# Whole float32 products in place of split single-pass products, in a fused attention and feed-forward layer

## Chip, core and metric

One core of one Trainium2 chip. The metric is the device time of one execution in microseconds (us). TensorE (PE) multiplies, VectorE (DVE), ScalarE (ACT) and GpSimd (POOL) work on elements, SyncE (SP) issues DMAs.

## What is computed

Eight sequences of 512 tokens with 256 features, one pre-norm layer: block-local attention (blocks of 128 tokens, squared relu instead of softmax), then a feed-forward part with ternary weights and 704 hidden units. Everything is float32. Cut to what matters:

```python
def attn(x, w_attn, w_o):                     # W = 128, w = T // W blocks
    q, k, v = jnp.split(x @ w_attn.T, 3, axis=-1)
    q = q / W
    ...                                       # bk2, bv2: the block before and the block itself
    sim = jnp.einsum('bwie,bwje->bwij', bq, bk2)
    sim = jnp.where(keep[None], sim, 0.0)
    attn = jnp.square(jax.nn.relu(sim))
    out = jnp.einsum('bwij,bwje->bwie', attn, bv2)
    return out.reshape(Bn, Tn, Dn) @ w_o.T

def ffn(x, w1, w2, w3):                       # q(w): clip(round(w / mean|w|), -1, 1)
    hidden = jax.nn.sigmoid(x @ q(w1).T) * (x @ q(w2).T)
    return hidden @ q(w3).T

x = x + attn(layernorm(x), w_attn, w_o)
x = x + ffn(layernorm(x), w1, w2, w3)
```

## The kernel before

All engines run at once, each with its own list of instructions; semaphores order them. All eight sequences stay in SBUF (`xs`). Weights are prepared first: the product of the query and key weights (`m_hi`, `m_lo`) and that of the value and output weights (`wvo_hi`, `wvo_lo`), each by `compose` (line 406) in whole float32; and the ternary weights `w12T` and `w3T`, which TensorE turns (`turn_ternary`) and ScalarE drains (`drain_ternary`).

For one sequence the attention part is: `turn` transposes the normalised x (8 transposes), `z_products` multiplies it by the composed query and key matrix, `u_products` by the composed value and output matrix, `scores` multiplies x by z in seven of the 128x128 blocks (computed as four pieces of 256 columns), `mask` and `squares` make the attention weights `at`, and `attend` multiplies them by u. `add_attention` adds the result to x. Then x is normalised again and transposed (8 transposes, `x2T`), `up` multiplies it by `w12T` in six steps n (five with two banks, one for the 64-row tails of both weights), `gates` is the sigmoid, `hidden` the product, and `down` multiplies hidden by `w3T` into two banks.

A product in this kernel is a sum of single-pass products of type float32r. Its operand is stored twice: rounded (`hi`, a ScalarE copy) and as the rest (`lo`, a subtraction on VectorE from the PSUM bank, or on GpSimd for hidden and `at`). Where both sides are split, `three` (line 288) issues high x high, high x low and low x high; where the weights are ternary, and so exact, `up` (line 348) and `down` (line 369) issue two. For the 64 tail rows, high and low halves are stacked in one 128-row tile `tail_st`, so one pass does both.

`step(a, f)` puts attention of sequence a and feed-forward of sequence f = a - 1 side by side; step 1 is written out, a loop does 2 to 6, step 7 is written out, and the last sequence's feed-forward follows alone. The order of TensorE's work in a step is by hand:

```python
z_products(a); up(f, 0); u_products(a); up(f, 1); up(f, 2); scores(a)
up(f, 3); up(f, 4); attend(a); down(f, 0); up(f, 5)
turn(a + 1, XT, ...); down(f, 1); down(f, 2); down(f, 3)
down(f, 4, ...)       # in pieces, with the two halves of turn(a, X2T, ...) between them
down(f, 5)
```

Attention's products and transposes go through two banks in turn (`a_bank`), which VectorE frees (`a_drained`) after the low half has been taken; `up` has two pairs of banks, freed by `hidden`; `down` has two.

Of the kernel before, what the change touches and what calls it, by code (L numbers as in the profile page):

```python
# [23 lines left out]
P = 128  # L24
# [19 lines left out]
FIRST_HIGHS = {(0, XT): 0, (0, ZT): 2, (0, UV): 4, (1, XT): 6, (1, ZT): 8, (1, UV): 10, (0, X2T): 12}  # L44
# [11 lines left out]


def highs_of(b, stage, last):

    if isinstance(b, int) and (b, stage) in FIRST_HIGHS:  # L60
        return FIRST_HIGHS[b, stage]
    if stage == XT:
        return b * 8 - 2
    if stage == X2T:
        return b * 8 + (6 if isinstance(b, int) and b == last else 8)
    return b * 8 + 2 + 2 * stage


def build(nc, x, w_attn, w_o, w1, w2, w3, out):
# [16 lines left out]
    with ExitStack() as ctx:  # L86
# [16 lines left out]
        m_hi, m_lo = sb("m_hi", [P, KD, D], F32R), sb("m_lo", [P, KD, D], F32R)  # L103
        wvo_hi, wvo_lo = sb("wvo_hi", [P, KD, D], F32R), sb("wvo_lo", [P, KD, D], F32R)
# [3 lines left out]
        w12T = sb("w12T", [P, KD, NCH, P], F32R)  # L108
        w3T = sb("w3T", [P, HC + 1, D], F32R)
# [15 lines left out]
        xT_hi, xT_lo = sb("xT_hi", [P, KD, T], F32R), sb("xT_lo", [P, KD, T], F32R)  # L125
        x2T_hi, x2T_lo = sb("x2T_hi", [P, KD, T], F32R), sb("x2T_lo", [P, KD, T], F32R)
        z_hi, z_lo = sb("z_hi", [P, KD, T], F32R), sb("z_lo", [P, KD, T], F32R)
        u_hi, u_lo = sb("u_hi", [P, NB, D], F32R), sb("u_lo", [P, NB, D], F32R)
        sc_pos = sb("sc_pos", [P, 2, 512])
        sc_sq = sb("sc_sq", [P, 2, 512])  # L130
        at_hi, at_lo = sb("at_hi", [P, 2, 512], F32R), sb("at_lo", [P, 2, 512], F32R)
        gate = sb("gate", [P, 2, T])
        hid = sb("hid", [P, 2, T])
        hid_hi, hid_lo = sb("hid_hi", [P, HC, T], F32R), sb("hid_lo", [P, HC, T], F32R)
# [14 lines left out]
        comp_hi, comp_done = sem("comp_hi"), sem("comp_done")  # L149
# [5 lines left out]
        prep_full, prep_drained = sem("prep_full"), sem("prep_drained")  # L155
# [5 lines left out]
        a_hi = sem("a_hi")  # L161
        a_drained = sem("a_drained")
        sq_ready, at_hi_ready, at_lo_ready = sem("sq_ready"), sem("at_hi_ready"), sem("at_lo_ready")
        up_full, gate_ready = sem("up_full"), sem("gate_ready")
        hid_ready = sem("hid_ready")
        hid_hi_ready, hid_lo_ready, hid_lo_last = sem("hid_hi_ready"), sem("hid_lo_ready"), sem("hid_lo_last")
# [42 lines left out]
        def xT_of(b):  # L209

            return (x2T_hi, x2T_lo) if isinstance(b, int) and b == 0 else (xT_hi, xT_lo)

        def low_of(n):

            if n < HC:
                return hid_lo[:, n, :], hid[:, n % 2, :], hid_hi[:, n, :]
            return tail_st[0:TAIL, :], hid[0:TAIL, n % 2, :], tail_hi[0:TAIL, :]
# [39 lines left out]
        def _(pe):  # L257
# [30 lines left out]
            def three(out_ap, terms):  # L288

                n = len(terms) * 3  # L290
                at = 0
                for lh, ll, rh, rl in terms:
                    for l, r in ((lh, rh), (lh, rl), (ll, rh)):
                        last = pe.matmul(out_ap, l, r, start=(at == 0), stop=(at == n - 1))  # L294
                        at += 1
                return last

            def z_products(b):

                x_hi, x_lo = xT_of(b)  # L300
                for m in range(KD):
                    bk = a_take(b, ZT, m, need=XT)
                    ms = slice(m * P, (m + 1) * P)
                    three(bk[:, :], [(m_hi[:, k, ms], m_lo[:, k, ms], x_hi[:, k, :], x_lo[:, k, :])
                                     for k in range(KD)]).then_inc(a_full, 1)

            def u_products(b):
                x_hi, x_lo = xT_of(b)
                for h in range(2):
                    bk = a_take(b, UV, h)  # L310
                    for j in (2 * h, 2 * h + 1):
                        js = slice(j * P, (j + 1) * P)
                        last = three(bk[:, (j % 2) * D:(j % 2 + 1) * D],
                                     [(x_hi[:, k, js], x_lo[:, k, js], wvo_hi[:, k, :], wvo_lo[:, k, :])
                                      for k in range(KD)])
                    last.then_inc(a_full, 1)

            def scores(b):
                x_hi, x_lo = xT_of(b)


                for h, parts in enumerate(([(0, 0, 0), (1, P, 2 * P)], [(3, 2 * P, 0), (2, 2 * P, 2 * P)])):
                    bk = a_take(b, SC, h, need=ZT)
                    for j, q0, c0 in parts:
                        js, qs = slice(j * P, (j + 1) * P), slice(q0, q0 + 2 * P)
                        last = three(bk[:, c0:c0 + 2 * P],
                                     [(x_hi[:, k, js], x_lo[:, k, js], z_hi[:, k, qs], z_lo[:, k, qs])
                                      for k in range(KD)])
                    last.then_inc(a_full, 1)
# [5 lines left out]
            def attend(b):  # L335
                for h in range(2):

                    bk = a_take(b, YA, h, need=UV)
                    pe.wait_ge(at_lo_ready, b * 2 + h + 1)
                    for i in (2 * h, 2 * h + 1):  # L340
                        terms = []
                        for j in ([i - 1] if i else []) + [i]:
                            g, c = AT[(j, i)]
                            terms.append((at_hi[:, g, c:c + P], at_lo[:, g, c:c + P], u_hi[:, j, :], u_lo[:, j, :]))
                        last = three(bk[:, (i % 2) * D:(i % 2 + 1) * D], terms)
                    last.then_inc(a_full, 1)

            def up(b, n):
# [11 lines left out]
                for g, c in enumerate(chunks):  # L360
                    at = 0
                    for k in range(KD):
                        for part in (x2T_hi, x2T_lo):
                            last = pe.matmul(up_bank[n % 2][g][:, :], w12T[:, k, c, :], part[:, k, :],  # L364
                                             start=(at == 0), stop=(at == 2 * KD - 1))
                            at += 1
                last.then_inc(up_full, 1)

            def down(b, n, tokens=range(NB)):

                if isinstance(b, int) and b == B - 1 and n >= NU - 2:

                    pe.wait_ge(hid_lo_last, n - (NU - 2) + 1)
                else:
                    pe.wait_ge(hid_lo_ready, b * NU + n + 1)
                if n == HC:

                    pe.wait_ge(hid_hi_ready, b * (NU + 1) + NU + 1)
                for j in tokens:
# [80 lines left out]
            def step(a, f, ahead, begun=False):  # L460
# [19 lines left out]
                if begun:  # L480

                    pe.wait_ge(prep_drained, N_FILLS)
                down(f, 0)
# [34 lines left out]
        def _(act):  # L518
            def high_pair(b, stage, dst, halves=range(2)):

                for h in halves:
                    act.wait_ge(a_full, turn_of(b, stage, B - 1) + h + 1)
                    act.activation(dst(h), bank_of(b, stage, h)[:, :], ACT.Copy).then_inc(a_hi, 1)  # L523

            def x_high(b):
                high_pair(b, XT, lambda k: xT_of(b)[0][:, k, :])

            def z_high(b):
                high_pair(b, ZT, lambda m: z_hi[:, m, :])

            def u_high(b, halves=range(2)):
                high_pair(b, UV, lambda h: u_hi[:, 2 * h:2 * h + 2, :].rearrange("p j d -> p (j d)"), halves)

            def x2_high(b):
                high_pair(b, X2T, lambda k: x2T_hi[:, k, :])

            def squares(b, h):
# [3 lines left out]
                if not (isinstance(b, int) and b == 0):  # L541

                    act.wait_ge(at_lo_ready, b * 2 + h - 1)
                act.activation(sc_sq[:, h, cols], sc_pos[:, h, cols], ACT.Square, scale=1.0 / WINDOW).then_inc(sq_ready, 1)
                act.activation(at_hi[:, h, cols], sc_pos[:, h, cols], ACT.Square, scale=1.0 / WINDOW).then_inc(at_hi_ready, 1)  # L545
# [13 lines left out]
            def hid_high(b, n):  # L559
                act.wait_ge(hid_ready, b * NU + n + 1)  # L560
                if n < HC:
                    act.activation(hid_hi[:, n, :], hid[:, n % 2, :], ACT.Copy).then_inc(hid_hi_ready, 1)  # L562
                else:
                    act.activation(tail_hi[0:TAIL, :], hid[0:TAIL, n % 2, :], ACT.Copy).then_inc(hid_hi_ready, 1)

            def tail_stack(b):

                act.activation(tail_st[TAIL:P, :], hid[0:TAIL, HC % 2, :], ACT.Copy).then_inc(hid_hi_ready, 1)

            def drain_ternary(ns):  # L570
                for n in ns:
                    act.wait_ge(prep_full, n + 1)
                    lo, hi = fill_range(n)
# [386 lines left out]
```

## Time and profile before

| | us |
|---|---|
| median of 3 runs | 252.26 |
| lowest and highest run | 250.58, 252.41 |
| span of the profiled execution | 249.0 |
| TensorE busy with matmuls | 241.9 |
| VectorE busy | 169.3 |
| ScalarE busy | 126.8 |
| GpSimd busy | 117.1 |

The span goes from the first to the last instruction of one profiled execution; the measured runs include what lies around it. Matmuls are pipelined: a record of one lasts longer than the distance to the next, so TensorE's busy time is not the sum of its records.

### The profile page before, as it was taken

Reading aid. Unit: us, or ns where it says so; the run is one execution under the profiler, and the core shown is the slowest. Engines: PE = TensorE matmul, PEld = TensorE weight load, DVE = VectorE, ACT = ScalarE, POOL = GpSimd, SP = SyncE. Lnnn points to the kernel's source line nnn. Section 1 sums busy time; section 2 is a strip of 40 time slices with the busy share of each in tenths; the row PEclk is TensorE's granted clock in tenths of the full one; section 3 lists DMA queues with packets and bytes.
Section 4 is the critical chain, followed back from the end, with each engine's and each line's share of the span. In section 5 each row is a group of like instructions: output and inputs, shape, how many; then the busy total and the mean of one; then the engine's idle time right before and its main releaser. Section 6 shows DMA issues by size and latency. Waiting matters only on the chain.

```text
span 249.0 us, 4807 instructions
## 1 busy us (share of the span) xinstructions
PE 241.9 (97%) x1594; PEld 217.8 (87%) x1594; DVE 169.3 (68%) x376; ACT 126.8 (51%) x226; POOL 117.1 (47%) x132
## 2 busy tenths in 40 slices
PE   7899989999999999999999999999999999999994
PEld 6789877899888988899888988899888998899884
DVE  3689997677684966777684966767684974457353
ACT  2576476645437534645446534546356444644460
POOL 2622794673067704574067613475057622565250
PEclk9999999999999999999999999999999999999999
DMA  7963450000200010000200001000200002000202
GB/s 224 345 200 106 149 170 1 1 3 1 84 3 0 1 65 21 0 0 0 84 0 0 0 33 51 0 0 0 84 0 0 0 3 81 0 3 0 84 3 84
DMA packets 11307, 11.75 MB, mean 47 GB/s; under 512 B 416, under 2 KB 11040, under 8 KB 11296
## 3 DMA queue, kind: packets, MB, share of 16 engines
q1 hardware_dynamic: 10480, 10.81, 13.5%
q10 hardware_dynamic: 816, 0.79, 0.9%
q8 instruction: 7, 0.11, 0.2%
q14 instruction: 4, 0.03, 0.0%
HBM read 7.41 MB, written 4.19 MB: 47 GB/s over the span
## 4 chain that ended last, share of the span: by engine, by line
PE 89%; DVE 4%; DMA 2%; ACT 1%; issue 1%; POOL 1%; SPq 0%; POOLq 0%
PE up L364 33%; PE a_bank L294 33%; PE d_bank L387 16%; PE a_bank L285 4%; DMA wat<-in_L_attn_w_attn_dram 2%; PE d_bank L410 2%; DVE z_lo L687 1%; DVE above L778 1%; DVE below L778 1%; ACT x2T_hi L523 1%; POOL rstd L859 1%; DVE x2T_lo L687 1%; ACT w12T L576 0%; PE up L285 0%; PE d_bank L402 0%
## 5 line engine op out<-in xcount | busy, mean ns | idle before, releaser
L874 POOL TENSOR_TENSOR hid_lo<-hid,hid_hi 128x512 fp32r<-128x512 f32 x39 | 50.9, 1305 | 95.0 <-ACT hid_hi L562 95.0
L364 PE MATMUL up<-x2T_hi,w12T 128*128 128x512 f32 x176 | 69.7, 396 | 0.8 <-ACT w12T L576 0.6
L364 PE MATMUL up<-x2T_lo,w12T 128*128 128x512 f32 x176 | 69.6, 396 | 0.0
L739 DVE TENSOR_TENSOR hid<-up,gate 128x512 f32<-128x512 f32 (+1 forms) x48 | 33.0, 687 | 45.7 <-ACT gate L553 45.4
L562 ACT ACTIVATE hid_hi<-hid 128x512 fp32r<-128x512 f32 x40 | 25.2, 630 | 31.5 <-DVE hid L739 31.5
L387 PE MATMUL d_bank<-w3T,hid_hi 128*128 128x256 f32 x160 | 40.7, 291 | 0.0
L364 PEld LDWEIGHTS up<-x2T_hi,w12T 128*128 128x128 f32 x176 | 33.1, 188 | 8.0 <-ACT w12T L576 0.8
L364 PEld LDWEIGHTS up<-x2T_lo,w12T 128*128 128x128 f32 x176 | 33.0, 188 | 7.0
L387 PE MATMUL d_bank<-w3T,hid_lo 128*128 128x256 f32 x160 | 39.1, 281 | 0.0
L553 ACT ACTIVATE gate<-up 128x512 f32<-128x512 f32 x40 | 23.5, 587 | 19.7 <-PE up L364 19.6
L681 DVE TENSOR_SCALAR xn<-xs,mv,rstd 128x256 f32 (+1 forms) x64 | 29.2, 507 | 2.1 <-POOL rstd L859 1.3
L387 PEld LDWEIGHTS d_bank<-w3T,hid_hi 128*128 128x128 f32 x160 | 30.2, 189 | 0.1
L387 PEld LDWEIGHTS d_bank<-w3T,hid_lo 128*128 128x128 f32 x160 | 30.2, 189 | 0.1
L669 DVE BATCH_NORM_STATS2 stats<-xs 128x6 f32 (+1 forms) x64 | 23.3, 415 | 4.2 <-DMA xs<-in_L_attn_x_dram 3.0
L881 POOL TENSOR_TENSOR at_lo<-sc_sq,at_hi 128x512 fp32r<-128x512 f32 (+1 forms) x16 | 19.3, 1227 | 8.2 <-ACT at_hi L545 8.1
L859 POOL TENSOR_TENSOR rstd<-veps,neg_half 128x2 f32<-128x2 f32 (+1 forms) x25 | 20.6, 824 | 2.1
L523 ACT ACTIVATE z_hi<-a_bank 128x512 fp32r<-128x512 f32 x16 | 9.6, 597 | 16.1 <-PE a_bank L294 16.1
L687 DVE TENSOR_TENSOR x2T_lo<-a_bank,x2T_hi 128x512 fp32r<-128x512 f32 x16 | 10.9, 690 | 9.3 <-ACT x2T_hi L523 9.3
L294 PE MATMUL a_bank<-u_hi,at_hi 128*128 128x256 f32 x56 | 16.0, 286 | 0.4 <-DVE z_lo L687 0.4
L294 PE MATMUL a_bank<-wvo_hi,xT_hi 128*128 128x256 f32 x56 | 15.8, 283 | 0.0
L294 PE MATMUL a_bank<-z_hi,xT_hi 128*128 128x256 f32 x56 | 15.8, 283 | 0.0
L294 PE MATMUL a_bank<-z_hi,xT_lo 128*128 128x256 f32 x56 | 15.8, 282 | 0.0
(126 smaller groups left out, 513.9 us busy)
## 6 DMA issues: line engine op xcount, KB each, us to landing
xs<-in_L_attn_x_dram SPq DMA_DIRECT2D x7, 512.0 KB, 4.2
out_dram<-xs SPq DMA_DIRECT2D x7, 512.0 KB, 2.9
w_n<-in_L_ffn_w_dram SPq DMA_DIRECT2D x2, 640.0 KB, 5.9
w_n<-in_L_ffn_w_dram SPq DMA_DIRECT2D x1, 704.0 KB, 8.1
wat<-in_L_attn_w_attn_dram SPq DMA_DIRECT2D x1, 512.0 KB, 5.7
out_dram<-xs SPq DMA_DIRECT2D x2, 256.0 KB, 2.2
xs<-in_L_attn_x_dram ACTq DMA_DIRECT2D x1, 256.0 KB, 3.6
xs<-in_L_attn_x_dram SPq DMA_DIRECT2D x1, 256.0 KB, 3.2
```

The costliest lines, as they stand in the source:

```text
L294: last = pe.matmul(out_ap, l, r, start=(at == 0), stop=(at == n - 1))
L364: last = pe.matmul(up_bank[n % 2][g][:, :], w12T[:, k, c, :], part[:, k, :], start=(at == 0), stop=(at == 2 * KD - 1))
L387: last = pe.matmul(d_bank[j // 2][:, (j % 2) * D:(j % 2 + 1) * D], part, w3T[:, n, :], start=(n == 0 and j % 2 == 0 and q == 0), stop=(n = ...
L553: g = act.activation(gate[:, n % 2, :], up_bank[n % 2][0][:, :], ACT.Sigmoid)
L562: act.activation(hid_hi[:, n, :], hid[:, n % 2, :], ACT.Copy).then_inc(hid_hi_ready, 1)
L669: dve.bn_stats(stats[:, j, :], xblk(b, j)).then_inc(stats_done, 1)
L681: dve.tensor_scalar(xn[:, j, :], xblk(b, j), mv[:, j, 0:1], rstd[:, j:j + 1], ALU.subtract, ALU.mult).then_inc(xn_ready, 1)
L687: dve.tensor_tensor(dst, bank_of(b, stage, h)[:, :], hi.bitcast(F32), ALU.subtract).then_inc(a_drained, 1)
L739: dve.tensor_tensor(hid[rows, n % 2, :], up_bank[n % 2][1 if n < HC else 0][rows, :], gate[rows, n % 2, :], ALU.mult).then_inc(hid_ready, 1)
L859: pool.tensor_tensor(rstd[:, blocks], veps[:, blocks], neg_half[:, blocks], ALU.pow).then_inc(rstd_ready, 1)
L874: pool.tensor_tensor(o, i, h.bitcast(F32), ALU.subtract).then_inc(hid_lo_ready, 1)
L881: pool.tensor_tensor(at_lo[:, h, cols], sc_sq[:, h, cols], at_hi[:, h, cols].bitcast(F32), ALU.subtract).then_inc(at_lo_ready, 1)
```

## The change

Every operand is stored once, in plain float32, and every product is one matmul instruction with both operands in float32. Only the 64 tail rows keep their stacked single-pass form, with weights of their own (`w3T_tail`). The rounded copies on ScalarE and the subtractions on GpSimd go, apart from the tail's; the subtractions on VectorE become copies of the bank (`keep`), and the copies of `m` and `wvo` are ScalarE's alone. `hidden` writes a tile of its own for every n. `squares` writes `at` once. The order of products in a step stays.

```diff
-            def three(out_ap, terms):
-
-                n = len(terms) * 3
-                at = 0
-                for lh, ll, rh, rl in terms:
-                    for l, r in ((lh, rh), (lh, rl), (ll, rh)):
-                        last = pe.matmul(out_ap, l, r, start=(at == 0), stop=(at == n - 1))
-                        at += 1
+            def product(out_ap, terms):
+
+                for at_, (l, r) in enumerate(terms):
+                    last = pe.matmul(out_ap, l, r, start=(at_ == 0), stop=(at_ == len(terms) - 1))
                 return last
...
-                    three(bk[:, :], [(m_hi[:, k, ms], m_lo[:, k, ms], x_hi[:, k, :], x_lo[:, k, :])
-                                     for k in range(KD)]).then_inc(a_full, 1)
+                    product(bk[:, :], [(mT[:, k, m * P:(m + 1) * P], xt[:, k, :]) for k in range(KD)]).then_inc(a_full, 1)
...
-                    at = 0
-                    for k in range(KD):
-                        for part in (x2T_hi, x2T_lo):
-                            last = pe.matmul(up_bank[n % 2][g][:, :], w12T[:, k, c, :], part[:, k, :],
-                                             start=(at == 0), stop=(at == 2 * KD - 1))
-                            at += 1
+                    last = product(up_bank[n % 2][g][:, :], [(w12T[:, k, c, :], x2T[:, k, :]) for k in range(KD)])
...
-                    parts = [hid_hi[:, n, js], hid_lo[:, n, js]] if n < HC else [tail_st[:, js]]
-                    for q, part in enumerate(parts):
-
-                        last = pe.matmul(d_bank[j // 2][:, (j % 2) * D:(j % 2 + 1) * D], part, w3T[:, n, :],
-                                         start=(n == 0 and j % 2 == 0 and q == 0), stop=(n == NU - 1 and q == len(parts) - 1),
-                                         skip_group_check=True)
+                    l, r = (hid[:, n, js], w3T[:, n, :]) if n < HC else (tail_st[:, js], w3T_tail[:, :])
+                    last = pe.matmul(d_bank[j // 2][:, (j % 2) * D:(j % 2 + 1) * D], l, r,
+                                     start=(n == 0 and j % 2 == 0), stop=(n == NU - 1), skip_group_check=True)
...
+            def tail_high(b):
+                act.wait_ge(hid_ready, b * NU + NU)
+                if not (isinstance(b, int) and b == 0):
+
+                    act.wait_ge(tail_lo_ready, b)
+                act.activation(tail_hi[0:TAIL, :], tail[0:TAIL, :], ACT.Copy).then_inc(tail_hi_ready, 1)
+                act.activation(tail_st[TAIL:P, :], tail[0:TAIL, :], ACT.Copy).then_inc(tail_copied, 1)
...
-            def low(b, stage, h, hi, dst):
-
-                dve.wait_ge(a_hi, highs_of(b, stage, B - 1) + h + 1)
-                dve.tensor_tensor(dst, bank_of(b, stage, h)[:, :], hi.bitcast(F32), ALU.subtract).then_inc(a_drained, 1)
+            def keep(b, stage, h, dst):
+
+                dve.wait_ge(a_full, turn_of(b, stage, B - 1) + h + 1)
+                dve.tensor_copy(dst, bank_of(b, stage, h)[:, :]).then_inc(a_drained, 1)
...
-            def hid_low(b, n):
-
-                pool.wait_ge(hid_hi_ready, b * (NU + 1) + n + 1)
-                o, i, h = low_of(n)
-                pool.tensor_tensor(o, i, h.bitcast(F32), ALU.subtract).then_inc(hid_lo_ready, 1)
```

## Rows read from the trace of the kernel before

**Rows 1.** The page's part 1 and the view of the cores: busy shares, span, granted clock.
```profile
PE 241.9 (97%) x1594; PEld 217.8 (87%) x1594; DVE 169.3 (68%) x376; ACT 126.8 (51%) x226; POOL 117.1 (47%) x132
...
core 0: 249.0 us, clock 1.000
```

**Rows 2.** Waits of TensorE: line, whom it waited for, total us, times, longest.
```profile
PE up L423 <- POOL ones L887: 1.2, 1, 1.2
PE d_bank L410 <- DMA wat<-in_L_attn_w_attn_dram: 1.1, 1, 1.1
PE up L364 <- ACT w12T L576: 0.6, 1, 0.6
PE a_bank L294 <- DVE z_lo L687: 0.4, 2, 0.2
PE d_bank L410 <- DVE m_lo L755: 0.2, 1, 0.2
PE up L364 <- DVE x2T_lo L687: 0.2, 1, 0.2
```

**Rows 3.** The chain that ended last, one pass of the loop: start us, us, what.
```profile
60.98 2.86 PE a_bank L294 x12
63.84 1.87 PE up L364 x8
65.70 2.84 PE a_bank L294 x24
68.54 3.73 PE up L364 x16
72.27 2.87 PE a_bank L294 x24
...
78.87 2.51 PE a_bank L294 x21
81.38 0.95 PE d_bank L387 x8
82.33 0.93 PE up L364 x4
83.26 0.87 PE a_bank L285 x8
84.13 3.08 PE d_bank L387 x26
87.21 0.44 PE a_bank L285 x4
87.65 0.47 PE d_bank L387 x4
...
88.56 0.71 PE d_bank L387 x6
```

**Rows 4.** TensorE in order of time, prologue: start us, us, what [idle before].
```profile
1.23 4.64 PE L423 MATMUL up<-ones 128*128 128x128 f32 x20 [1.23 <-POOL ones L887]
7.00 1.99 PE L410 MATMUL d_bank<-wat 128*128 128x256 f32 x8 [1.13 <-DMA wat<-in_L_attn_w_attn_dram]
...
10.50 1.97 PE L410 MATMUL d_bank<-woT,wat 128*128 128x256 f32 x8 [0.20 <-DVE m_lo L755]
```

**Rows 5.** Lines 410 and 423: duration ns min/median/max, first and last start us.
```profile
L410 PE MATMUL d_bank<-wat x8: 379/379/483, 7.0 to 8.6; 128*128 128x256 f32 x8
...
L410 PE MATMUL d_bank<-woT,wat x8: 379/379/454, 10.5 to 12.1; 128*128 128x256 f32 x8
...
L423 PE MATMUL up<-ones x20: 421/421/582, 1.2 to 5.4; 128*128 128x128 f32 x20
```

**Rows 6.** Groups by line: loads of down's single passes, busy us, mean ns.
```profile
L387 PEld LDWEIGHTS d_bank<-w3T,hid_lo 128*128 128x128 f32 x160 | 30.2, 189 | 0.1
```

**Rows 7.** Groups by line: the low halves on GpSimd and of z on VectorE.
```profile
L874 POOL TENSOR_TENSOR hid_lo<-hid,hid_hi 128x512 fp32r<-128x512 f32 x39 | 50.9, 1305 | 95.0 <-ACT hid_hi L562 95.0
...
L687 DVE TENSOR_TENSOR z_lo<-a_bank,z_hi 128x512 fp32r<-128x512 f32 x16 | 11.0, 690 | 6.1 <-ACT z_hi L523 6.1
```

More of the change, by code:

```diff
@@ L55, in turn_of @@
     return b * A_USES + 2 + 2 * stage
[L58 to L66, printed above, removed]
 def build(nc, x, w_attn, w_o, w1, w2, w3, out):
@@ L102, in build @@
         w3_n = sb("w3_n", [P, KD, H])
-        m_hi, m_lo = sb("m_hi", [P, KD, D], F32R), sb("m_lo", [P, KD, D], F32R)
-        wvo_hi, wvo_lo = sb("wvo_hi", [P, KD, D], F32R), sb("wvo_lo", [P, KD, D], F32R)
+        mT, wvo = sb("mT", [P, KD, D]), sb("wvo", [P, KD, D])
         above12, below12 = sb("above12", [P, NCH, D], BF16), sb("below12", [P, NCH, D], BF16)
@@ L107, in build @@
         above3, below3 = sb("above3", [P, KD, H3], BF16), sb("below3", [P, KD, H3], BF16)
-        w12T = sb("w12T", [P, KD, NCH, P], F32R)
-        w3T = sb("w3T", [P, HC + 1, D], F32R)
+        w12T = sb("w12T", [P, KD, NCH, P])
+        w3T = sb("w3T", [P, HC, D])
+        w3T_tail = sb("w3T_tail", [P, D], F32R)
         abs_part = sb("abs_part", [P, 3 * PS])
@@ L124, in build @@
         xn1, xn2 = sb("xn1", [P, NB, D]), sb("xn2", [P, NB, D])
[L125 to L128, printed above, removed]
+        xT, x2T = sb("xT", [P, KD, T]), sb("x2T", [P, KD, T])
+        z = sb("z", [P, KD, T])
+        u = sb("u", [P, NB, D])
         sc_pos = sb("sc_pos", [P, 2, 512])
-        sc_sq = sb("sc_sq", [P, 2, 512])
-        at_hi, at_lo = sb("at_hi", [P, 2, 512], F32R), sb("at_lo", [P, 2, 512], F32R)
+        at = sb("at", [P, 2, 512])
         gate = sb("gate", [P, 2, T])
-        hid = sb("hid", [P, 2, T])
-        hid_hi, hid_lo = sb("hid_hi", [P, HC, T], F32R), sb("hid_lo", [P, HC, T], F32R)
+        hid = sb("hid", [P, HC, T])
+        tail = sb("tail", [TAIL, T])
         tail_hi = sb("tail_hi", [TAIL, T], F32R)
@@ L209, in xT_of @@
         def xT_of(b):
[L211 to L217, printed above, removed]
+            return x2T if isinstance(b, int) and b == 0 else xT
         def xblk(b, j, n=1):
@@ L311, in u_products @@
                     for j in (2 * h, 2 * h + 1):
[L312 to L315, printed above, removed]
+                        last = product(bk[:, (j % 2) * D:(j % 2 + 1) * D],
+                                       [(xt[:, k, j * P:(j + 1) * P], wvo[:, k, :]) for k in range(KD)])
                     last.then_inc(a_full, 1)
             def scores(b):
-                x_hi, x_lo = xT_of(b)
+                xt = xT_of(b)
                 for h, parts in enumerate(([(0, 0, 0), (1, P, 2 * P)], [(3, 2 * P, 0), (2, 2 * P, 2 * P)])):
@@ L324, in scores @@
                     for j, q0, c0 in parts:
[L325 to L328, printed above, removed]
+                        last = product(bk[:, c0:c0 + 2 * P],
+                                       [(xt[:, k, j * P:(j + 1) * P], z[:, k, q0:q0 + 2 * P]) for k in range(KD)])
                     last.then_inc(a_full, 1)
@@ L343, in attend @@
                             g, c = AT[(j, i)]
-                            terms.append((at_hi[:, g, c:c + P], at_lo[:, g, c:c + P], u_hi[:, j, :], u_lo[:, j, :]))
-                        last = three(bk[:, (i % 2) * D:(i % 2 + 1) * D], terms)
+                            terms.append((at[:, g, c:c + P], u[:, j, :]))
+                        last = product(bk[:, (i % 2) * D:(i % 2 + 1) * D], terms)
                     last.then_inc(a_full, 1)
@@ L518, in _ @@
         def _(act):
[L519 to L535, printed above, removed]
             def squares(b, h):
@@ L540, in squares @@
                 act.wait_ge(a_drained, turn_of(b, SC, B - 1) + h + 1)
[L541 to L545, printed above, removed]
+                act.activation(at[:, h, cols], sc_pos[:, h, cols], ACT.Square, scale=1.0 / WINDOW).then_inc(at_ready, 1)
             def gates(b, n):
@@ L573, in drain_ternary @@
                     lo, hi = fill_range(n)
+                    if n == N_FILLS - 1:
+                        act.activation(w3T_tail[:, :], FILL_BANKS[n][:, D:2 * D], ACT.Copy).then_inc(tail_weights, 1)
+                        hi -= KD
                     dst = w12T[:, :, :, :].rearrange("p k c q -> p (k c q)") if n < len(FILLS12) else \
@@ L639, in step @@
                 squares(a, 1)
-                for n in (3, 4):
+                for n in (3, 4, 5):
                     gates(f, n)
-                    hid_high(f, n)
-                gates(f, 5)
-                if ahead:
-                    x_high(a + 1)
-                hid_high(f, 5)
-                tail_stack(f)
-                x2_high(a)
+                tail_high(f)
             step(1, 0, True, begun=True)
@@ L654, in _ @@
             last = B - 1
-            for n in range(NU - 1):
+            for n in range(NU):
                 gates(last, n)
-                if n < NU - 2:
-                    hid_high(last, n)
-            gates(last, NU - 1)
-            hid_high(last, NU - 2)
-            hid_high(last, NU - 1)
-            tail_stack(last)
+            tail_high(last)
         @block.vector
@@ L682, in normalise, with x_keep, z_keep, u_keep @@
                                       ALU.subtract, ALU.mult).then_inc(xn_ready, 1)
-            def low(b, stage, h, hi, dst):
-                dve.wait_ge(a_hi, highs_of(b, stage, B - 1) + h + 1)
-                dve.tensor_tensor(dst, bank_of(b, stage, h)[:, :], hi.bitcast(F32), ALU.subtract).then_inc(a_drained, 1)
-            def x_low(b):
+            def keep(b, stage, h, dst):
+                dve.wait_ge(a_full, turn_of(b, stage, B - 1) + h + 1)
+                dve.tensor_copy(dst, bank_of(b, stage, h)[:, :]).then_inc(a_drained, 1)
+            def x_keep(b):
                 for k in range(KD):
-                    low(b, XT, k, xT_of(b)[0][:, k, :], xT_of(b)[1][:, k, :])
-            def z_low(b, chunks=range(KD)):
+                    keep(b, XT, k, xT_of(b)[:, k, :])
+            def z_keep(b, chunks=range(KD)):
                 for m in chunks:
-                    low(b, ZT, m, z_hi[:, m, :], z_lo[:, m, :])
-            def u_low(b, halves=range(2)):
+                    keep(b, ZT, m, z[:, m, :])
+            def u_keep(b, halves=range(2)):
                 for h in halves:
-                    hs = slice(2 * h, 2 * h + 2)
-                    low(b, UV, h, u_hi[:, hs, :].rearrange("p j d -> p (j d)"),
-                        u_lo[:, hs, :].rearrange("p j d -> p (j d)"))
-            def x2_low(b):
+                    keep(b, UV, h, u[:, 2 * h:2 * h + 2, :].rearrange("p j d -> p (j d)"))
+            def x2_keep(b):
                 for k in range(KD):
-                    low(b, X2T, k, x2T_hi[:, k, :], x2T_lo[:, k, :])
+                    keep(b, X2T, k, x2T[:, k, :])
             def mask(b, h):
@@ L731, in hidden @@
                 dve.wait_ge(gate_ready, b * NU + n + 1)
-                if not (isinstance(b, int) and b == 0 and n < 2):
-                    dve.wait_ge(hid_lo_ready, b * NU + n - 1)
-                if n == HC % 2 and not (isinstance(b, int) and b == 0):
-                    dve.wait_ge(hid_hi_ready, b * (NU + 1))
+                if n == HC and not (isinstance(b, int) and b == 0):
+                    dve.wait_ge(tail_copied, b)
+                    dve.wait_ge(tail_lo_ready, b)
+                o = hid[:, n, :] if n < HC else tail[0:TAIL, :]
                 rows = slice(0, P) if n < HC else slice(0, TAIL)
-                dve.tensor_tensor(hid[rows, n % 2, :], up_bank[n % 2][1 if n < HC else 0][rows, :], gate[rows, n % 2, :],
+                dve.tensor_tensor(o, up_bank[n % 2][1 if n < HC else 0][rows, :], gate[rows, n % 2, :],
                                   ALU.mult).then_inc(hid_ready, 1)
@@ L753, in _ @@
                 normalise(0, mv1, rstd1, rstd1_ready, h + 1, xn1, xn1_ready, (2 * h, 2 * h + 1))
-            dve.wait_ge(comp_hi, 1)
-            dve.tensor_tensor(m_lo[:, :, :].rearrange("p k d -> p (k d)"), d_bank[0][:, :],
-                              m_hi[:, :, :].rearrange("p k d -> p (k d)").bitcast(F32), ALU.subtract).then_inc(comp_done, 1)
-            x_low(0)
+            x_keep(0)
             dve.wait_ge(x_loaded, 32)
@@ L778, in compare @@
                 dve.tensor_scalar(out, src, t[:, c:c + 1], None, op).then_inc(ternary_ready, 1)
-            z_low(0, (0,))
+            z_keep(0, (0,))
             thresholds(0, slice(TAIL, P))
-            z_low(0, (1,))
+            z_keep(0, (1,))
             normalise(1, mv1, rstd1, rstd1_ready, 3, xn1, xn1_ready)
-            u_low(0, (0,))
+            u_keep(0, (0,))
             dve.wait_ge(thr_ready, 4)
             compare(above12[:, 0:HC, :], w12_n[:, 0:HC, :], thr, 0, ALU.is_gt)
-            u_low(0, (1,))
-            x_low(1)
+            u_keep(0, (1,))
+            x_keep(1)
             dve.wait_ge(caps_ready, 4)
@@ L802, in _ @@
             normalise(0, mv2, rstd2, rstd2_ready, 2, xn2, xn2_ready, (2, 3))
-            u_low(1)
-            x2_low(0)
+            u_keep(1)
+            x2_keep(0)
             dve.wait_ge(thr_ready, 10)
@@ L831, in step @@
                 if ahead:
-                    x_low(a + 1)
-                x2_low(a)
+                    x_keep(a + 1)
+                x2_keep(a)
                 add_ffn(f)
@@ L842, in _ @@
                 hidden(last, n)
-            for n in (NU - 2, NU - 1):
-                dve.wait_ge(hid_hi_ready, last * (NU + 1) + n + 1)
-                o, i, h = low_of(n)
-                dve.tensor_tensor(o, i, h.bitcast(F32), ALU.subtract).then_inc(hid_lo_last, 1)
             add_ffn(last)
@@ L868, in inv_std2, with tail_low @@
                             slice(2 * h, 2 * h + 2))
-            def hid_low(b, n):
-                pool.wait_ge(hid_hi_ready, b * (NU + 1) + n + 1)
-                o, i, h = low_of(n)
-                pool.tensor_tensor(o, i, h.bitcast(F32), ALU.subtract).then_inc(hid_lo_ready, 1)
-            def at_low(b):
-                for h in range(2):
-                    cols = slice(0, 512) if h == 0 else slice(P, 512)
-                    pool.wait_ge(sq_ready, b * 2 + h + 1)
-                    pool.wait_ge(at_hi_ready, b * 2 + h + 1)
-                    pool.tensor_tensor(at_lo[:, h, cols], sc_sq[:, h, cols], at_hi[:, h, cols].bitcast(F32),
-                                       ALU.subtract).then_inc(at_lo_ready, 1)
+            def tail_low(b):
+                pool.wait_ge(tail_hi_ready, b + 1)
+                pool.tensor_tensor(tail_st[0:TAIL, :], tail[0:TAIL, :], tail_hi[0:TAIL, :].bitcast(F32),
+                                   ALU.subtract).then_inc(tail_lo_ready, 1)
             pool.memset(ident[:, :], 0.0).then_inc(zeroed, 1)
@@ L934, in _ @@
             step(B - 1, B - 2, False)
-            for n in range(NU - 2):
-                hid_low(B - 1, n)
+            tail_low(B - 1)
 _INS = ['L0_attn_x', 'L0_attn_w_attn', 'L0_attn_w_o', 'L0_ffn_w1', 'L0_ffn_w2', 'L0_ffn_w3']
```

77 lines of the change are left out of this document (20 added, 57 removed).

## The prediction

> **What bounds the kernel now.** I read four views. The page's first part shows TensorE busy for 97% of the span, with VectorE at 68%, ScalarE at 51% and GpSimd at 47%; the view of the cores gives the span, 249.0 us, and the granted clock, 1.000 [rows 1]. Busy time alone can mislead, because matmul records overlap, so the second view is what TensorE waited for: 3.7 us in all. Of this 2.3 us lies before the first product (the ones, then the first weights), and 1.4 us in four entries later, all in the prologue [rows 2]. The third view is the chain that ended last. Over one pass of the loop it holds nothing but TensorE: 28.3 us from 60.98 to the end of its last entry, 88.56 + 0.71 = 89.27 [rows 3]. So TensorE's own pace sets the time, and a change of its work goes into the span one for one. Work taken from the other engines is worth nothing beyond those 1.4 us.
>
> The rows of the chain also give the pace at which products really follow each other, which the records' durations don't. A 512-column single pass takes 3.73/16 = 0.233 us. The seven entries with 256 columns hold 24 + 24 + 21 + 8 + 26 + 4 + 6 = 113 passes in 2.84 + 2.87 + 2.51 + 0.95 + 3.08 + 0.47 + 0.71 = 13.43 us: 0.119 us each. The 12 passes of z take 2.86 us, the 44 of up 1.87 + 2 x 3.73 + 0.93 = 10.26 us (the entry of 68.54 stands twice in a step), and the 16 transposes 0.87 + 2 x 0.44 = 1.75 us. That is one step: 28.3 us. The kernel does the work of eight such steps: five passes of the loop, two steps written out, and the rest in the prologue and behind the last step.
>
> **What one whole float32 product costs.** The kernel before already has some: the two compositions of weights at line 410, four 128x256 products each, and each is shown as 8 matmul records. So a product is two records. In the first group the last record starts at 7.00 + 1.99 - 0.379 = 8.61 us; the first took 0.483 instead of the median 0.379 us, so it counts from 7.10; seven steps in 1.51 us are 0.215 us each. In the second group: from 10.575 to 12.09, 0.217 us [rows 4, 5]. I take 0.216, so 0.432 us per 128x256 product against 0.119 for one single pass: 3.64 times. At 2.4 GHz, 256 columns at two cycles each are 0.2133 us, so a record costs two cycles per column and about 3 ns. The ones at line 423 bear this out at the other level: (4.64 - 0.421 - 0.161)/19 = 0.2136 us per 128 columns, two cycles at 1.2 GHz [rows 4, 5]. (The granted clock reads 1.000 over the whole span all the same [rows 1], so a fall to the lower level would have to be read from the pace.)
>
> The trace has no 512-column product in whole float32. Bounds: 4 x 0.2133 = 0.853 us from streaming alone, below; above, four times the single pass of the same size, 4 x 0.233 = 0.933, because that pass itself is 20 ns over its 0.2133. Between them, the same two-cycle record with a fixed 3 ns gives 0.859 and with a proportional one 2 x 0.432 = 0.864. The nearest rows are those of line 410, the same mode; I take 0.862. For the 256-column product the bounds are 0.427 and 4 x 0.119 = 0.475; I take 0.432. The 128x128 loads don't set this pace: they last 0.189 us in down's single passes, and there follow each other every 0.119 us [rows 6].
>
> The Trainium skill (FP8 and Floating Point Precision, TensorE Precision Notes) says that true float32 takes four passes through the array. The trace bears out four times the streaming, not four times the measured pass: 0.432, where the rule on the 0.119 would give 0.475. What the rule makes of the whole time stands among the rivals.
>
> **The sum for one step.** Before, attention's z, u, scores and attend take three passes per product, up takes two, down takes two (its 64-row tail one). After, each is one product:
> - z: 12 passes become 4 products of 512 columns, 2.86 -> 3.45 us.
> - up: 44 passes become 22 products of 512 columns, 10.26 -> 18.96 us.
> - u, scores, attend: 69 passes become 8 + 8 + 7 = 23 products of 256 columns, 8.22 -> 9.94 us.
> - down: 40 passes become 20 products, and 4 single-pass tail products stay, 5.21 -> 8.64 + 0.48 = 9.12 us.
> - 16 transposes stay, 1.75 us.
>
> Together 28.30 -> 43.22 us: 14.92 more. In eight: +119.4 us. So going from three passes to four cycles per column costs little, and from two to four nearly doubles the feed-forward half. This is where most of the time comes from: up alone adds 8 x 8.7 = 69.6 us.
>
> **What it removes.** On ScalarE the rounded copies of hidden, of the four kinds of banks and of the attention weights go; on GpSimd the low halves do (50.9 us of hid_lo alone) [rows 7]. All of it lay under TensorE's work in the loop, so it is worth nothing there. In the prologue the wait on m_lo (0.2 us) goes with m_lo, the two on z_lo (0.4) and those on w12T and x2T_lo (0.8) shrink, as ScalarE is freer and each stretch of TensorE's cover is longer. I take the whole 1.4 us off; none of it is the other bound. Nothing behind the last product changes: addition and store stay.
>
> **What it adds.** VectorE now copies each bank whole, where it subtracted (0.69 us at 128x512 [rows 7]); it no longer waits for ScalarE's copy first, so every bank comes free earlier. Each copy is hidden by the products between its bank's fill and the next user; were that cover gone, eight steps with one copy bare would cost 8 x 0.69 = 5.5 us. The down products wait for hidden itself, which is earlier than before by a copy and a subtraction. The tail's chain (two copies on ScalarE, GpSimd's subtraction of 1.3 us) keeps its length (for the last sequence GpSimd subtracts in VectorE's place, 0.6 us longer) and is hidden by down's n = 1 to 4, 4 x 1.73 us. One more piece in the drain of the last bank of w3 (w3T_tail) lies behind up's longer work. No DMA is changed.
>
> **The time.** 249.0 + 119.4 - 1.4 = 367.0 us of span. The median of the runs, 252.26, stands 3.3 above this execution's span; what lies around the span is not touched, so 370.3 us.
>
> **Rivals.**
> 1. Whole float32 pays the single pass's price four times in a dense stream. If that holds at 512 columns alone (0.933), it is 0.071 x 208 = 14.8 us more: 385 us. If at 256 too (0.475), 0.043 x 344 = 14.8 us on top: 400 us. For it: the single 512-column pass is 9% over its streaming, which may be the reading of the operand. Against: the 256-column pass is 11% over, and line 410 is not. The passes rule of the Trainium skill cited above, taken on measured passes, is this case. Chance 8% for 385, 2% for 400.
> 2. The other side: loads and instructions, not columns, limit the stream, so that a record of whole float32 costs what a single pass does. Then a step is 2 x 26 x 0.233 + 2 x 43 x 0.119 + 0.48 + 1.75 = 24.6 us, 3.7 less, and the time 252.3 - 8 x 3.7 - 1.4 = 221 us, faster. It decides for faster as soon as a record costs under about 0.14 us per 256 columns. For it: weight loads are busy 87% of the span. Against: records of line 410 are 0.216 us apart, with loads no longer than elsewhere. The Trainium skill (Perfetto Trace Analysis, Engine Utilization) has the array at half rate for FP32_LOW_HIGH; read as two ordinary passes, that would be this case. Chance 4%, a quarter of it for a pace near the break-even.
> 3. The clock falls to 1.2 GHz in the new stream: the float32 work doubles. One step at that level costs its 41 us of float32 once more, 411 us in all; the whole stream some 330 more, 700 us. Against: the ones and line 410 are whole float32, and the pace went from the lower level to the higher between them, at 7.00 at the latest. Chance 3%.
> 4. A new wait of TensorE on VectorE's copies at the joint of two steps, with two copies bare, 1.4 us: 8 x 1.4 = 11 more, 381 us. Against: z's 3.45 us lie before up needs x2T. Chance 3%.
>
> **How the numbers follow.** The forecast has 80%, with its own range 364 to 378: below, streaming alone (0.009 x 208 + 0.005 x 344 = 3.6 us less) and the fastest run's distance to the span (1.6 in place of 3.3); above, half of the way to 0.933, 7.4 us. The range given, 363 to 381, takes in rival 4 and leaves out the others, 17%. A measurement of this kernel tells about 1% from no change: faster 3%, same 1%, slower 96%.
>
> **What would show it.** TensorE busy near all of the span; no entry of its waits over 1 us behind the first product; line-364 products two records each, 0.43 us apart; products of attention and down 0.216 us apart; a step of 43.2 us in the chain; GpSimd's 128x512 subtractions gone. I am wrong if 512-column records stand more than 0.44 us apart, if a step holds anything but TensorE, or if a slower clock shows in the records' pace.

## The result, and the profile after

| | before, us | after, us |
|---|---|---|
| median of 4 runs | 251.42 | 366.61 |
| span of the profiled execution | 249.0 | 364.6 |
| TensorE busy | 241.9 | 358.8 |
| one step of the loop | 28.28 | 43.11 |

The ratio is 1.4603, with a 95% interval of 1.4532 to 1.4675: slower, within the range and 3.7 us under the predicted time. Executions of one kernel fall into two groups 1.6 to 1.9 us apart (the kernel before: about 250.5 and 252.4 us), so small differences below are taken within one group.

The busy shares (part 1 of the page of the changed kernel) and what TensorE waited for:

```profile
PE 358.8 (98%) x1378; PEld 238.7 (65%) x1378; DVE 163.6 (45%) x372; ACT 61.9 (17%) x107; POOL 48.6 (13%) x78
```

```profile
PE up L381 <- POOL ones L777: 1.2, 1, 1.2
PE d_bank L368 <- DMA wat<-in_L_attn_w_attn_dram: 0.8, 1, 0.8
PE up L270 <- ACT w12T L514: 0.5, 1, 0.5
```

ScalarE has lost half of its work and GpSimd more than half [rows 1, 7], and it bought almost nothing: TensorE has 216 records fewer and is busy 116.9 us longer. Of the four later waits of before [rows 2] one is left, 0.5 us.

The same stretch of the loop as in [rows 3], in the chain that ended last (start us, us, what):

```profile
75.57 3.43 PE a_bank L270 x8
79.00 3.43 PE up L270 x8
82.43 3.45 PE a_bank L270 x16
85.89 6.87 PE up L270 x16
92.75 3.45 PE a_bank L270 x16
...
103.07 3.02 PE a_bank L270 x14
106.09 1.73 PE d_bank L346 x8
107.82 1.72 PE up L270 x4
109.54 0.88 PE a_bank L264 x8
110.41 5.61 PE d_bank L346 x26
116.03 0.44 PE a_bank L264 x4
116.46 0.87 PE d_bank L346 x4
...
117.77 0.91 PE d_bank L346 x6
118.68 3.43 PE a_bank L270 x8
```

The step is still TensorE's alone, 118.68 - 75.57 = 43.11 us. Every product is two records. The up row of 16 records lasts 6.87 us, so a 512-column record takes 0.429 us and a product 0.859; a 256-column one takes 3.45/16 = 0.216 us, a product 0.431. Entry by entry against [rows 3]: z 2.86 -> 3.43, up 10.26 -> 3.43 + 2 x 6.87 + 1.72 = 18.89, u 2.84 -> 3.45, scores 2.87 -> 3.45, attend 2.51 -> 3.02, the first down 0.95 -> 1.73.

### The profile page after: what moved, and what is told of

Same layout as the page of the kernel before. It is cut to its first block, busy times and chain, and to the rows that moved or that the text cites. A ratio compares the mean times of both kernels' runs of the same rounds, so it can differ in the third digit from the quotient of the medians.

```text
span 364.6 us, 4061 instructions
## 1 busy us (share of the span) xinstructions
PE 358.8 (98%) x1378; PEld 238.7 (65%) x1378; DVE 163.6 (45%) x372; ACT 61.9 (17%) x107; POOL 48.6 (13%) x78
## 4 chain that ended last, share of the span: by engine, by line
PE 97%; DMA 1%; ACT 0%; DVE 0%; SPq 0%; issue 0%
PE up L270 42%; PE a_bank L270 29%; PE d_bank L346 20%; PE a_bank L264 3%; DMA wat<-in_L_attn_w_attn_dram 1%; PE d_bank L368 1%; ACT w12T L514 0%; PE up L361 0%; PE up L360 0%; PE d_bank L264 0%; PE up L264 0%; DVE xs L653 0%; PE d_bank L360 0%; PE d_bank L361 0%; PE d_bank L389 0%; SPq L206 0%
## 5 line engine op out<-in xcount | busy, mean ns | idle before, releaser
L270 PE MATMUL up<-x2T,w12T 128*128 128x512 f32 x352 | 156.2, 593 | 0.5 <-ACT w12T L514 0.5
L270 PEld LDWEIGHTS up<-x2T,w12T 128*128 128x128 f32 x352 | 66.6, 190 | 74.4 <-issue 72.7
L647 DVE TENSOR_TENSOR hid<-up,gate 128x512 f32<-128x512 f32 x40 | 27.7, 691 | 113.3 <-ACT gate L490 113.3
L346 PE MATMUL d_bank<-w3T,hid 128*128 128x256 f32 x320 | 73.8, 379 | 0.0
L346 PEld LDWEIGHTS d_bank<-w3T,hid 128*128 128x128 f32 x320 | 59.2, 190 | 8.1 <-issue 1.0
L270 PE MATMUL a_bank<-u,at 128*128 128x256 f32 x112 | 25.5, 380 | 0.0
L270 PE MATMUL a_bank<-wvo,xT 128*128 128x256 f32 x112 | 25.4, 380 | 0.0
L270 PE MATMUL a_bank<-z,xT 128*128 128x256 f32 x112 | 25.3, 379 | 0.0
L270 PE MATMUL a_bank<-xT,mT 128*128 128x512 f32 x56 | 25.2, 592 | 0.0
L270 PEld LDWEIGHTS a_bank<-z,xT 128*128 128x128 f32 x112 | 21.3, 190 | 5.9 <-issue 3.3
```

Of the source, the lines that this page charges most:

```text
L270: last = pe.matmul(out_ap, l, r, start=(at_ == 0), stop=(at_ == len(terms) - 1))
L647: dve.tensor_tensor(o, up_bank[n % 2][1 if n < HC else 0][rows, :], gate[rows, n % 2, :], ALU.mult).then_inc(hid_ready, 1)
```

## The experiments

### The old stream on the new dependencies

The changed kernel with more passes per product: passes is 3 in attention and 2 in up and down. The tiles mT, wvo, w12T, w3T, xT, x2T, z, u, at and hid are declared float32r, so that each matmul is a single pass.

```diff
-        w12T = sb("w12T", [P, KD, NCH, P])
...
+        w12T = sb("w12T", [P, KD, NCH, P], F32R)
...
-                for at_, (l, r) in enumerate(terms):
-                    last = pe.matmul(out_ap, l, r, start=(at_ == 0), stop=(at_ == len(terms) - 1))
...
+                n = passes * len(terms)
+                for at_ in range(n):
+                    l, r = terms[at_ // passes]
+                    last = pe.matmul(out_ap, l, r, start=(at_ == 0), stop=(at_ == n - 1))
```

> The changed kernel's tiles, copies and waits (one tile per operand, no low halves on ScalarE or GpSimd), but TensorE issues the kernel before's stream: three single passes per attention product, two per up and down product, all of them on the one rounded operand. The low halves are left out, so its output is not the reference's. Theory 'TensorE's stream alone': the price of the change is the passes; relief of the other engines is worth only the prologue's stalls, 2.2 us by the two traces, so 251.4 - 2.2 = 249.2 us (248.4 to 250.2). Rival 'the relief is worth more, and was eaten by dearer products': 246 us or less. Rival 'the relief is worth nothing and the prologue's gain came from longer cover': 251 us or more.

Measured 248.77 us, ratio to before 0.9928 (0.9911 to 0.9945). The relief of the other engines, alone, is worth 1.8 us, in span 249.0 -> 247.2; a step takes 28.22 us in its chain, where it took 28.28. The waits of TensorE in it:

```profile
PE up L385 <- POOL ones L781: 1.2, 1, 1.2
PE d_bank L372 <- DMA wat<-in_L_attn_w_attn_dram: 1.1, 1, 1.1
PE up L272 <- DVE x2T L602: 0.6, 1, 0.6
PE a_bank L272 <- DVE z L602: 0.2, 1, 0.2
```

The waits on m_lo and w12T have gone. Of those on VectorE's copies, that on z has shrunk (0.4 to 0.2 us) and that on x2T has grown (0.2 to 0.6): 0.8 us of the 1.4 [rows 2] are left. So the theory holds: nearly all of the change is in TensorE's stream.

### Attention whole, feed-forward in two passes

Only x2T, w12T, w3T and hid are float32r; up and down issue two passes. The first sequence's xT gets a tile of its own.

```diff
-        xT, x2T = sb("xT", [P, KD, T]), sb("x2T", [P, KD, T])
+        xT, x2T = sb("xT", [P, KD, T]), sb("x2T", [P, KD, T], F32R); xT0 = sb("xT0", [P, KD, T])
...
-                    last = product(up_bank[n % 2][g][:, :], [(w12T[:, k, c, :], x2T[:, k, :]) for k in range(KD)])
+                    last = product(up_bank[n % 2][g][:, :], [(w12T[:, k, c, :], x2T[:, k, :]) for k in range(KD)], 2)
```

> As the changed kernel in attention (whole float32 products); up and down in two single passes each on one rounded operand (the low halves of x2T and hidden are left out, so its output is not the reference's). Theory, additive prices: attention costs 13.35 us per step in place of 11.08, so 8 x 2.27 = 18.2 us over passes_322, 267.4 us; against the changed kernel 99 us less. Rival 'a switch between the two kinds of product costs something': over 270 us.

Measured 268.29 us (266.3 to 268.4), ratio 1.0711 (1.0693 to 1.0729), so the rival of over 270 us falls; the profiled execution took 266.46 us, its span is 264.7. One step, from its chain:

```profile
63.27 3.43 PE a_bank L272 x8
66.70 1.86 PE up L272 x8
68.56 3.45 PE a_bank L272 x16
72.02 3.73 PE up L272 x16
...
93.84 3.43 PE a_bank L272 x8
```

30.57 us: attention's entries are those of the changed kernel, those of up and down are those of before, each at its own price; the two kinds side by side cost nothing more. The spans share out the change: relief 247.2 - 249.0 = -1.8; attention 264.7 - 247.2 = +17.5; feed-forward 364.6 - 264.7 = +99.9. That they come to +115.6, the difference of the spans before and after, is so by construction; the check is the steps: 43.11 - 30.57 = 12.54 us, eight times 100.3, for the feed-forward part, and 30.57 - 28.22 = 2.35, eight times 18.8, for attention, less what a shorter wait and weights 0.3 us earlier take off in the prologue. Attention adds so little because it paid three passes per product before, where up and down paid two.

### One pass per product

The first edit with passes = 1 throughout: every low half is gone.

> One single pass per product in place of a whole float32 one, on rounded operands; all low halves are left out, so its output is not the reference's. TensorE then has 5.1 (up) + 0.95 (z) + 47 x 0.119 + 1.75 = 13.4 us per step. Theory: VectorE, with some 19 us per step of its own, and the chains between engines become the bound: about 185 us (170 to 205). Rival 'TensorE's stream is the bound down to here too': 150 us or less.

Measured 190.81 and 191.71 us with a granted clock of 0.985 and 0.986, which is a ratio of 0.7634 (0.7612 to 0.7655); two more executions, at 0.957 and 0.939, took 193.79 and 195.23 us. All lie within the theory's 170 to 205: with products this short TensorE is no longer the bound. Its page (part 1) and the longest waits of TensorE; the profiled execution is the one with the clock at 0.957, so only shares and releasers are read from it:

```profile
PE 145.7 (76%) x826; PEld 113.5 (59%) x826; DVE 157.2 (82%) x372; ACT 59.9 (31%) x107; POOL 48.9 (25%) x78
```

```profile
PE a_bank L264 <- DVE xT L602: 11.8, 6, 2.0
PE a_bank L264 <- DVE xs L635: 7.7, 12, 0.8
PE up L272 <- DVE hid L651: 4.6, 8, 0.7
...
```

VectorE is the busiest engine, and TensorE waits for it at the transposes and banks. Here, where products are cheap, the relief of ScalarE and GpSimd should be worth more than under whole float32; that is not shown, as no single-pass version that still splits its operands was run. For whoever can do with operands rounded once, this version beats both kernels by far.

### Fewer columns in whole float32

One of the four pieces of scores computes 256 columns of which 128 are used.

```diff
-                for h, parts in enumerate(([(0, 0, 0), (1, P, 2 * P)], [(3, 2 * P, 0), (2, 2 * P, 2 * P)])):
+                for h, parts in enumerate(([(0, 0, 0, 2 * P), (1, P, 2 * P, 2 * P)], [(3, 3 * P, P, P), (2, 2 * P, 2 * P, 2 * P)])):
```

> The changed kernel with one of the four pieces of scores cut from 256 to the 128 columns that are used (same result). Theory, price by column: two products per sequence at half of 0.432 us, 8 x 0.43 = 3.4 us less, 363.2 us. Rival, loads set the least distance of two records at about 0.19 us: only 0.8 us less, 365.8 us.

Measured 363.35 us against 366.61 for the changed kernel. The entry of scores (its chain):

```profile
92.04 3.04 PE a_bank L270 x16
```

3.45 -> 3.04 us, so two products lost 0.41 us and a 128-column record takes 0.216 - 0.103 = 0.113 us. A floor of 0.19 us does not exist. Two cycles per column and 3 ns would be 0.110 us, so this fits a price by column; but it can't be told from a floor of 0.11 us, which the next experiment finds for single passes.

### The same cut in single passes

> The kernel before with one of the four pieces of scores cut from 256 to the 128 columns that are used (same result): six single passes per sequence of 128 columns in place of 256. Theory, price by column with 9 to 11% over the streaming: 6 x (0.119 - 0.061) x 8 = 2.8 us less, 247.8 us. Rival 'single passes are held up by their loads, not by columns': 128-column passes at 0.1 us or more, 0.9 us less at most, 249.7 us.

Measured 250.09 us, ratio 0.9963 (0.9937 to 0.9990), which is some 0.4 us less. The theory (2.8 us less) fails, the rival holds. TensorE in order of time, kernel before with the cut (start us, us):

```profile
101.32 0.28 PE L294 MATMUL a_bank<-z_hi,xT_lo 128*128 128x256 f32 x1
101.44 0.22 PE L294 MATMUL a_bank<-z_hi,xT_hi 128*128 128x128 f32 x1
101.50 0.28 PE L294 MATMUL a_bank<-z_lo,xT_hi 128*128 128x128 f32 x1
101.62 0.27 PE L294 MATMUL a_bank<-z_hi,xT_lo 128*128 128x128 f32 x1
101.73 0.27 PE L294 MATMUL a_bank<-z_hi,xT_hi 128*128 128x128 f32 x1
101.84 0.27 PE L294 MATMUL a_bank<-z_lo,xT_hi 128*128 128x128 f32 x1
```

The first 128-column pass is 0.06 us from the next, as its columns want; then the distance is 0.11 us. Something other than columns sets a least distance of 0.11 us for these passes, each of which has a 128x128 load of its own; that it is the load is a reading, not shown: no run changed the load alone. Nor is it so for every load of 128 columns. In the prologue of the kernel before, the 128-column bf16 products that turn the ternary weights have a load each as well, of 98 ns where the float32r ones last some 189, and stand 0.056 us apart (15 steps from the first to the last of these):

```profile
25.39 0.23 PE L402 MATMUL up<-ident_bf,above 128*128 128x128 bf16 x1
...
26.23 0.22 PE L403 MATMUL up<-nident_bf,below 128*128 128x128 bf16 x1
```

The Trainium skill (TensorE: Matmul & The Clock Gate, LDWEIGHTS) puts a load at its columns over 1.2 GHz, for 128 of them 107 ns. The trace agrees for float32r, with its 0.11 us, and not for bf16, where the 0.056 us of the trace decide.

### What a single pass of float32r holds over its columns

The kernel before with the operands of up and down in bf16 (w12T, w3T, x2T_hi, x2T_lo, hid_hi, hid_lo, tail_hi, tail_st; the first sequence's xT gets float32r tiles of its own), and a kernel with this and the cut of scores at once.

```diff
-        w12T = sb("w12T", [P, KD, NCH, P], F32R)
-        w3T = sb("w3T", [P, HC + 1, D], F32R)
+        w12T = sb("w12T", [P, KD, NCH, P], BF16)
+        w3T = sb("w3T", [P, HC + 1, D], BF16)
```

> The kernel before with the halves and weights of up and down in bf16 in place of float32r (two passes as before; the halves keep 8 bits each, so the result is coarser). It tells what makes a single pass of float32r longer than its columns. Theory 'the 4-byte operands': 512-column passes fall from 0.233 to 0.216 us and 256-column ones from 0.119 to 0.109: 352 x 0.0175 + 352 x 0.010 = 9.7 us less, 240.9 us. Rival 'a fixed cost per instruction or of the two loads per product': no change, 250.6 us.

> Both edits at once: bf16 halves in up and down, and the narrow piece of scores. If the prices add: 250.6 - 9.7 - 2.8 = 238.1 us. Rival 'another engine becomes the bound' (VectorE is busy for 169 of 249 us): 241 us or more.

Measured 246.07 us, ratio 0.9811 (0.9758 to 0.9865), and 245.66 us, ratio 0.9774 (0.9723 to 0.9825). Of the 9.7 us that the theory of the first gives, 4.5 came; of the 12.5 of both together, 4.9, so there the rival of another bound (241 us or more) holds, and what the cut adds is within the scatter. Rows from the chain of the first, and what TensorE waited for:

```profile
59.91 2.95 PE a_bank L295 x12
...
67.44 3.47 PE up L365 x16
70.91 1.44 PE a_bank L295 x12
...
72.70 0.68 DVE hid L740
...
84.74 0.61 DVE xT_lo L688
...
85.47 0.67 PE a_bank L286 x4
...
87.67 2.94 PE a_bank L295 x12
```

```profile
PE a_bank L286 <- DVE xT_lo L688: 1.3, 5, 0.3
```

The passes are as short as expected: 3.47/16 = 0.217 us in place of 0.233. But the chain leaves TensorE after scores' first bank and comes back only at the transposes of the next sequence; a wait on xT_lo is new, once in a step. To part this from a cost of switching types, the same operands on the relieved kernel (the first experiment, with bf16 in up and down):

> As passes_322 (248.8 us), with the operands of up and down in bf16 in place of float32r, two passes each on one operand; the low halves are left out, so its output is not the reference's. It tells why before_bf16 gained 4.5 us where the shorter passes come to 9.7 (320 x 0.010 + 352 x 0.0165 = 9.0 without the tail's). Theory 'the other engines came late': with their work gone here the whole gain shows, 239.8 us. Rival 'each switch between bf16 and float32r products costs 0.1 to 0.2 us' (eight to ten per step): 246 us. Between them: both.

Measured 240.42 us in one execution and 242.02 to 242.40 in three. The profiled one is of the three, and TensorE in order of time shows where it is longer: at the first weights. First its line, then that of passes_322 (start us, us, ... [idle before]):

```profile
6.84 3.55 PE L372 MATMUL d_bank<-wat 128*128 128x256 f32 x8 [0.97 <-DMA wat<-in_L_attn_w_attn_dram]
...
7.01 1.99 PE L372 MATMUL d_bank<-wat 128*128 128x256 f32 x8 [1.14 <-DMA wat<-in_L_attn_w_attn_dram]
```

Its records start 0.43 us apart, two cycles per column at 1.2 GHz, where those of passes_322 (all four executions within 0.2 us) have the pace of 2.4 GHz; that is 1.56 us, about the 1.6 by which the 240.42 us lie lower. Against passes_322, where the first weights took 1.99 us, the one like it is the execution of 240.42: the gain is 248.77 - 240.42 = 8.3 us, near the theory's 9.0, and the rival of 246 us falls. The step is TensorE's again:

```profile
60.22 2.80 PE a_bank L272 x12
63.02 1.74 PE up L272 x8
64.76 2.84 PE a_bank L272 x24
67.59 3.47 PE up L272 x16
...
85.80 0.44 PE d_bank L349 x4
...
87.37 2.80 PE a_bank L272 x12
```

27.15 us against 28.22 in passes_322, so 1.07 per step, and the shorter passes (0.217 for 0.233, 0.110 for 0.119 us) make 44 x 0.016 + 40 x 0.009 = 1.06: switching costs nothing that shows. Eight such steps are 8.6 us. In the kernel before, the same edit brought 0.52 per step (28.28 -> 87.67 - 59.91 = 27.76). So half of it was lost to the chain through the engines that split the operands: the kernel before stood at most about half a microsecond per step from their bound, though TensorE was 97% busy (at most, because GpSimd's subtractions of hidden are shorter with a bf16 result, 1.17 us for 1.31). Both this version and the one with the cut beat the kernel before by about 2% (by the intervals 1.4 to 2.4% and 1.8 to 2.8%), with halves of 8 bits in the feed-forward part.

## Why the prediction was right

- **The bound.** TensorE's stream alone set the time, before and after. The loop's chain is TensorE only in both, and passes_322 shows that all the work taken from other engines was worth 1.8 us.
- **A whole float32 product in two records of two cycles per column, read from line 410.** It held: 0.431 us per 256-column product against 0.432. That line 410 showed it was luck in part: in the profiled execution of ffn_bf16 the same products have the pace of 1.2 GHz, 0.43 us per record.
- **The unseen 512-column product.** It was put at 0.862 between 0.853 and 0.933, and measured 0.859: a fixed 3 ns per record, not a share. The Trainium skill (TensorE: Matmul & The Clock Gate, Back-to-back issue gap) has matmuls at the full clock follow each other after their columns at 2.4 GHz plus 2.5 ns. With two cycles per column the trace agrees: 1024 cycles are 0.4267 us, and the record takes 0.429.
- **The sum for a step.** 43.22 predicted, 43.11 measured; +14.83 in place of +14.92.
- **The stalls.** This term was mis-sized: 1.4 us was taken off, and more went. The first pass of the loop starts 14.6 us later than before, where the prediction's prices, without stalls, give 2 x 2.31 for two attentions and 12.61 for one feed-forward, 17.2. Of the 2.6 us between, 0.4 are an earlier arrival of the first weights (the first product at 6.64 in place of 7.00 us), and 2.2 are what is left for stalls. The rows of waits understate a stall, because the first record after it is stretched too: the first pass after a wait on z_lo, at 26.63 us in the kernel before, is followed by the next after 0.22 us, where 0.12 is usual. Behind the loop another 0.6 us went. About half of these 2.8 us is relief: in passes_322, where the weights arrive as before, the loop starts 1.1 us earlier than before and what follows it is 0.4 us shorter (its other 0.3 us lie within the loop). The rest came only with the longer products; it was not taken apart further.
- **What lies around the span.** Also mis-sized: 3.3 us, the distance from the profiled span to a median of three. In every execution listed with its span the distance is 1.7 to 1.9 us; here 366.37 - 364.6 = 1.8. So the profiled span of 249.0 belongs with an execution of 250.6 to 250.9 us, and not with the median of 252.26. From the span of 364.6 to the median of 366.61 it is 2.0 us, so this is 1.3 of the 3.7 us missed. The other 2.4 lie in the span: 2.6 and 0.6 by the bullet above, and 0.5 in the five passes of the loop, less the 1.4 taken off, which is 2.3, and roundings.
- **Rival 1**, a dearer 512-column product or all four passes at the measured single-pass price: fallen, at 0.859 and 0.431. The Trainium skill's rule of four passes (FP8 and Floating Point Precision, TensorE Precision Notes) is borne out in array cycles only; a single pass of float32r has 9 to 11% on top that whole float32 does not pay.
- **Rival 2**, loads and not columns: fallen for whole float32, whose records would have had to be 0.119 us apart, and under 0.14 for a gain, and are 0.216. But it holds something true for single passes: the floor of 0.11 us. The sentence of the prediction that loads don't set the pace holds for the 0.216 us of a float32 record; beside a 256-column single pass of 0.119 us the floor stands just below.
- **Rival 3**, the clock: the granted clock stays at 1.000, and the pace is that of 2.4 GHz from the first weights to the last step.
- **Rival 4**, bare copies at the joint: no wait of TensorE inside the loop at all.

## What to carry to other kernels

Price a matrix product by array cycles: whole float32 costs four cycles per column, so it is cheaper than four passes alone, a fifth dearer than three (attention 11.08 -> 13.35 us per step), and nearly double two. Exact (ternary) weights need two passes only, and there whole float32 is the dearest choice. Before relieving other engines, ask what they hide under; before shortening the bound engine's work, ask how far behind the next bound stands: a busy share of 97% told neither.

## What the runs showed of the hardware that was not expected

- Single passes of float32r are longer than their columns in a way that whole float32 is not: 0.233 us for 512 columns, 0.119 for 256, against 0.217 and 0.110 in bf16; a record of whole float32 has 3 ns over its cycles at either size. Up in bf16 shows that it is tied to the operand's type; whether the reading of the moving operand or the load of the stationary one is behind it was not taken apart, since one product with two types was not tried.
- In attention's scores, 128-column passes of float32r stand 0.11 us apart, where 128-column products in bf16, each with its load, stand 0.056 us apart. Cutting columns from 256 to 128 saves 48% of a record in whole float32 (0.216 -> 0.113), and 8% in single passes (0.119 -> 0.11).
- The level of TensorE's clock at the first weights differs between executions of one program. In ffn_bf16's trace, after the products of ones and 0.97 us of idleness, the first weights' eight records take 3.55 us, the pace of 1.2 GHz, and all that follows has the pace of 2.4; in the other traces, after 0.77 to 1.60 us of idleness, they take 1.99. The granted clock reads 1.000 in ffn_bf16 as in passes_322. These 1.56 us are nearly all of the 1.6 by which this execution is longer than the shortest of its kernel. Whether the same parts the 250.5 and 252.4 us of the kernel before is not shown, as no trace of its longer kind was kept.
